# Chunk mask and two hat functions of a gathered spline convolution placed in PSUM

### What is the reference?

```python
def spline_basis(pseudo):            # degree-1 B-spline, 5 knots in each of 3 dimensions
    pos = pseudo * (KS - 1)
    i0 = jnp.clip(jnp.floor(pos), 0, KS - 2).astype(jnp.int32)
    frac = pos - i0
    basis = jnp.prod(jnp.where(combos[None] == 1, frac[:, None, :], 1.0 - frac[:, None, :]), axis=-1)
    idx = jnp.sum((i0[:, None, :] + combos[None]) * jnp.asarray(_STRIDES)[None, None, :], axis=-1)
    return (basis, idx)

def spline_conv(x, row, col, basis, idx, W, b):
    z = jnp.einsum('ni,kio->nko', x, W).reshape(N * K, Fout)
    gathered = z[col[:, None] * K + idx]
    msg = jnp.einsum('es,eso->eo', basis, gathered)
    out = jax.ops.segment_sum(msg, row, num_segments=N)
    deg = jax.ops.segment_sum(jnp.ones_like(msg[:, 0]), row, num_segments=N)
    return out / jnp.maximum(deg, 1.0)[:, None] + b
...
new_pseudo = jnp.clip(pseudo + t[col] - t[row], 0.0, 1.0)
basis2, idx2 = spline_basis(new_pseudo)
return spline_conv(x, row, col, basis2, idx2, conv_w, conv_b)
```

### What does the change do?

In the last spline, one more PSUM bank is taken. It holds the mask, copied once at the start, and the second and third hat functions. The minimum of the two ramps becomes two instructions: one for hats two and three, which writes PSUM, and one for the first hat, which writes SBUF as before. `pair` reads the second hat, `basis` the third and `spread` the mask from PSUM; their other operands and their outputs stay in SBUF. The other two spline stages compute as before.

```diff
@@ banks
         if self.near is not None:
             self.ps_shift = ps("ps_shift", [P, TB, 3])
+            vec = ps("ps_vec", [P, 512])
+            self.hats = vec[:, 0:TB * 10].rearrange("p (t d k) -> p t d k", d=2, k=5)
+            self.ps_mask = vec[:, TB * 10:TB * 10 + self.CR]
@@ begin_vector
         ch.step(nc.vector.memset(self.carry[:], 0.0))
+        if self.near is not None:
+            ch.step(nc.vector.tensor_copy(self.ps_mask, self.mask[:]))
@@ points
-        ch.step(nc.vector.tensor_tensor(up[:], up[:], down[:], ALU.min))
         v = up[:].rearrange("p (t d) k -> p t d k", d=3)
+        second, third = v[:, :, 1, :], v[:, :, 2, :]
+        if self.near is not None:
+            w = down[:].rearrange("p (t d) k -> p t d k", d=3)
+            ch.put(nc.vector.tensor_tensor(self.hats, v[:, :, 1:3, :], w[:, :, 1:3, :], ALU.min))
+            ch.step(nc.vector.tensor_tensor(v[:, :, 0, :], v[:, :, 0, :], w[:, :, 0, :], ALU.min))
+            second, third = self.hats[:, :, 0, :], self.hats[:, :, 1, :]
+        else:
+            ch.step(nc.vector.tensor_tensor(up[:], up[:], down[:], ALU.min))
         if self.fin > 1:
             ch.step(nc.vector.tensor_mul(self.pair[:].rearrange("p t (a b) -> p t a b", a=5),
-                                         v[:, :, 0, :].unsqueeze(3).to_broadcast(b55), v[:, :, 1, :].unsqueeze(2).to_broadcast(b55)))
+                                         v[:, :, 0, :].unsqueeze(3).to_broadcast(b55), second.unsqueeze(2).to_broadcast(b55)))
...
                 nc.vector.tensor_mul(self.basis[k][:].rearrange("p t (a b) -> p t a b", b=5),
                                      self.pair[:, ts, :].unsqueeze(3).to_broadcast(b255),
-                                     v[:, ts, 2, :].unsqueeze(2).to_broadcast(b255)).then_inc(self.bases, 1)
+                                     third[:, ts, :].unsqueeze(2).to_broadcast(b255)).then_inc(self.bases, 1)
@@ spread
+            mask = self.mask[:] if self.near is None else self.ps_mask
             nc.vector.tensor_mul(self.spread_to[s % 2][:], rows.unsqueeze(3).to_broadcast(bx),
-                                 self.mask[:].unsqueeze(1).unsqueeze(1).to_broadcast(bx)).then_inc(self.spreads, 1)
+                                 mask.unsqueeze(1).unsqueeze(1).to_broadcast(bx)).then_inc(self.spreads, 1)
```

More of the change, by code:

```diff
@@ L1211, in __init__ @@
         self.pos = sb("pos", [P, TB, 3])
+        self.hats = None
         self.up, self.down = sb("up", [P, TB * 3, 5]), sb("down", [P, TB * 3, 5])
```

### What did one profiled run look like?

How to read it: one execution, slowest core, us unless ns; L and a number is a source line. 1 busy time by engine, 2 the same in 40 slices (tenths; PEclk the granted TensorE clock), 3 DMA queues, 4 the chain that set the end, 5 groups by cost and what they waited for, 6 DMA issues and landing times. The chain is left out here.

```text
span 7645.4 us, 95068 instructions
## 1 busy us (share of the span) xinstructions
PE 4682.6 (61%) x31067; PEld 3402.3 (45%) x31067; DVE 4077.2 (53%) x8014; ACT 1655.9 (22%) x2811; POOL 4714.7 (62%) x4319
## 2 busy tenths in 40 slices
PE   5444443866467777776564467999992444444433
PEld 4444443655345555554442334555552333333322
DVE  7555554879655555555431306777763444444433
ACT  1111110138533333333220000000001222222211
POOL 2777775010177777777435045777765777777764
PEclk9999998679889999888777688999996777777766
DMA  4222220023422222226856491111111111111285
GB/s 77 71 75 73 75 75 17 22 85 159 130 48 50 49 49 49 49 49 43 35 28 215 133 323 36 37 37 37 37 33 23 18 17 17 17 18 17 17 14 14
DMA packets 417822, 452.80 MB, mean 59 GB/s; under 512 B 268446, under 2 KB 339903, under 8 KB 417356
## 3 DMA queue, kind: packets, MB, share of 16 engines
q0 software_dynamic: 137696, 130.26, 17.1%
q1 hardware_dynamic: 218712, 297.95, 12.5%
q10 hardware_dynamic: 61344, 23.69, 1.4%
HBM read 369.77 MB, written 82.19 MB: 59 GB/s over the span
## 5 line engine op out<-in xcount | busy, mean ns | idle before, releaser
L938 POOL DMA_INDIRECT at_far<-att_table,at_rec x1184 | 1387.7, 1172 | 838.9 <-DMA at_rec<-rec_r 400.7
L1497 POOL DMA_INDIRECT p_far<-table,p_rec x1184 | 1335.9, 1128 | 478.0 <-issue 360.2
L2092 PE MATMUL g_l_ps_sum<-g_l_row,g_l_of 128*128 128x400 f32 x3224 | 1085.1, 500 | 19.0 <-DVE g_l_of L2046 19.0
L533 POOL DMA_INDIRECT rec_r<-so_r_rec,so_r_place x806 | 835.6, 1037 | 245.5 <-issue 245.5
L2022 POOL DMA_INDIRECT g_l_got<-table,g_l_index x806 | 835.2, 1036 | 245.5 <-issue 245.5
L2092 PEld LDWEIGHTS g_l_ps_sum<-g_l_row,g_l_of 128*128 128x128 f32 x3224 | 613.4, 190 | 491.2 <-DVE g_l_of L2046 20.2
L1395 PE MATMUL p_ps_outer<-p_spread,p_basis 128*25 128x40 f32 (+1 forms) x4736 | 767.0, 342 | 76.8 <-DVE p_spread L1341 69.1
L1395 PEld LDWEIGHTS p_ps_outer<-p_spread,p_basis 128*25 128x25 f32 (+1 forms) x4736 | 653.7, 185 | 196.6 <-issue 93.9
L1395 PE MATMUL at_bank<-p_spread,p_basis 64*125 64x256 f32 x4736 | 627.5, 418 | 94.8 <-ACT p_outer L1450 94.8
L488 PE MATMUL so_r_look<-so_r_table,so_r_lo_t 128*128 128x26 f32 x1612 | 425.1, 435 | 311.1 <-DVE so_r_table L432 311.1
L1421 PE MATMUL p_ps_by_chunk<-p_fold,p_run 128*128 128x32 f32 x148 | 37.8, 395 | 929.2 <-DVE p_run L1351 929.2
(11 more groups left out here) (451 smaller groups left out, 6156.9 us busy)
## 6 DMA issues: line engine op xcount, KB each, us to landing
adjacent<-ad_by_chunk SPq DMA_DIRECT2D x74, 800.0 KB, 3.3
g_l_counts<-adjacent SPq DMA_DIRECT2D x74, 800.0 KB, 6.7
g_l1d_counts<-adjacent SPq DMA_DIRECT2D x74, 800.0 KB, 6.8
so_r_row<-pad_src SPq DMA_DIRECT2D x62, 832.0 KB, 6.2
so_r_low<-pad_lo_src SPq DMA_DIRECT2D x62, 416.0 KB, 4.7
at_far<-att_table,at_rec POOLq DMA_INDIRECT x1184
p_far<-table,p_rec POOLq DMA_INDIRECT x1184
rec_r<-so_r_rec,so_r_place POOLq DMA_INDIRECT x806
```

What stands on the lines that cost most here:

```text
L533: pool.indirect_dma_start(out=o.rec[:, :], out_offset=bass.IndirectOffsetOnAxis(ap=place[b][:, j:j + 1], axis=0), in_=rec[b][:, j, :], in_ ...
L938: pool.indirect_dma_start(out=far[b][:, t, :], out_offset=None, in_=g.att_table[:, :], in_offset=bass.IndirectOffsetOnAxis(ap=rec[b][:, t, ...
L1497: pool.indirect_dma_start(out=sl.far[b][:, t, :], out_offset=None, in_=table[:, :], in_offset=bass.IndirectOffsetOnAxis(ap=sl.rec[b][:, t, ...
L2092: last = nc.tensor.matmul(ps_sum[k][:], of4[b][:, j, :, :].rearrange("p k f -> p (k f)"), row1[b][:, j, k * COLS:(k + 1) * COLS], start=Fa ...
```

### What were the times without the change?

| | before |
|---|---|
| median of 3 runs | 7646.77 us (7642.71 to 7656.37) |
| profiled execution: its time, its span | 7647.28 us, 7645.4 us |
| granted TensorE clock, mean | 0.849 |
| busy over the span: GpSimd, TensorE, VectorE, ScalarE | 62%, 61%, 53%, 22% |
| gathers of the last spline (L1497) | 1184, 1335.9 us busy |
| GpSimd idle before them | 478.0 us, of which 360.2 us issue |
| VectorE idle before L1292, waiting for the gathers | 745.7 us, 37 times |
| 6800 to 7000 us: busy GpSimd, TensorE, VectorE, ScalarE | 157.04, 87.59, 81.30, 38.37 us of 200 |
| DMA busy in tenths, the last eight of 40 slices | 1 1 1 1 1 2 8 5 |

### Faster or slower?

Run time went down by 2.3%.

The median is 7470.5 us (7456.6 to 7483.1, 8 runs) against 7651.57 us before (7630.67 to 7668.94, 8 runs): a ratio of 0.9766, 95% interval [0.9751, 0.9781]. By the ratio that is 179 us less; the medians differ by 181. The profiled execution has a span of 7462.3 us, against 7645.4 us.

A forecast was written before the change was run, and what follows sets the result against it. The prediction took GpSimd's gathers, stalled by VectorE instructions, to bound the last spline except its last six blocks, which wait for transfers. 30 blocks x 6.0 us = 180 us; 7647 - 180 = 7467 us, range 7448 to 7515 us.

The forecast's parts named there:

- GpSimd's gathers pace the last spline: Last spline: each VectorE block starts when its 32 gathers have landed; 46.2 us per block, undisturbed gathers would take 39.9 us.
- The rival that a PSUM operand slows the long products by a tenth: Last spline: gathers aren't let through, each block waits 0.6 us longer, time about 7665 us; chance of slower 0.04.
- a gather waits until the running VectorE instruction ends: Last spline: gathers issued during basis products take 1.84 us, during spreads 1.97 us, instead of 0.94 us.
- one operand in PSUM lets it through: Basis products and all eight spreads with one PSUM operand no longer hold up gathers; about 5.9 us per block go.
- The prediction's only hint: The gather at 6225.81 us waits about until the spreads end at 6226.96 us, then runs usual length beside the PSUM-reading scan.
- 5.9 us of stall removed per block: Last spline: gathers' stall beside basis products and spreads goes; the block falls from 46.2 to about 40.2 us.
- 0.3 us left under the hat arithmetic: Last spline: some 0.3 us of stall per block stays, since the hat arithmetic still reads SBUF alone.
- the last six wait for their transfers: Last six blocks of the last spline, 54.8 us each, wait for DMA transfers, not GpSimd, and won't gain.
- The split minimum and the copy of the mask: Last spline: they add some tenths of a microsecond to VectorE, which idles 17 us and more per block.

### Why was the prediction right?

Predicted were 7467 us, in a range of 7448 to 7515 us; measured were 7470.5 us.

**What sets the end.** The prediction said that GpSimd's gathers pace the last spline, and not VectorE, which does the changed instructions. That held: the basis product takes 2.24 us before and 2.23 us after, the spread 1.22 us, VectorE's total is 4079 us instead of 4077, and yet the time fell by 179 us (ratio 0.9766). Between the starts of block 0 and block 30 a block went from 46.24 to 40.18 us; 30 of those 6.06 us are 182 us, of 183 us between the two traces. VectorE still waits for the gathers at each block, 570.6 us in all instead of 745.7. The rival that a PSUM operand slows the long products by a tenth fails by the same durations.

**Why the gathers were slow.** The prediction said that a gather waits until the running VectorE instruction ends if that one has two operands in SBUF, and that one operand in PSUM lets it through. This is the main cause of the measured gain, and it was shown: with the same instructions in the same order, and only the tile of mask and hats moved from PSUM back to SBUF, the kernel took as long as before the change (ratio 0.9999 [0.9989, 1.0008]) and gathers of 1.85 to 2.07 us stood again beside the basis products. With the mask alone in PSUM the gathers beside the spreads became 0.94 us and 103 us were gained; with the hats alone those beside the basis products did and 70 us were gained. The sum, 173 us, is about the whole change's, an estimated 178 us on the chip of those runs; by blocks, 3.77 and 2.29 us make the whole change's 6.06 us. So neither the split minimum nor an interplay of the stalls matters. The Trainium skill, "SBUF — State Buffer", section "Who interferes with whom", says that a VectorE instruction with two SBUF inputs contends with a GpSimd instruction that reads SBUF, and that one with at most one SBUF input outside the two-port modes doesn't. This case's traces agree, 1.85 to 2.07 us beside two SBUF operands against 0.94 us beside one. The runs don't tell which access of the gather it is that waits.

**The evidence for it in the trace of before.** The prediction's only hint that a PSUM operand lets a gather through was the scan, which reads PSUM: a gather that had waited for the spreads ran on beside it without a second wait. The conclusion was right, but the hint didn't carry it. In the same block a gather begins at 6221.51 us, waits for the first of the two basis products (6220.30 us and an estimated 2.24 us, so until 6222.54), and ends at 6223.35 us. Its last 0.81 us run beside the second product, which reads two SBUF operands, and there is no second wait there either. So a gather that has waited once runs on beside either kind, and before the change not one gather of the last spline begins beside the scan. What the prediction named did not tell that PSUM would help; that this step came out was luck, as far as its evidence goes. In the trace after, 22 gathers do begin beside the scan, and none takes more than 0.95 us.

**The size.** Predicted were 5.9 us of stall removed per block and 0.3 us left under the hat arithmetic, and a block of 40.2 us (46.2 - 5.9 would be 40.3; the sum of the forecast took 6.0). Of 6.2 us of stretch per block before, up to block 30, 3.8 stood under the spreads, 2.0 under the basis products, 0.2 under the product of two hats (`pair`) and some 0.2 under the positions and hat arithmetic (sums of each gather's excess over 0.944 us, by the VectorE instruction that it met). After, 0.16 us per block is left: the stretch under `pair`, which also got an operand from PSUM, went too. The block came out at 40.18 us.

**The term that kept the gain from being larger.** Thirty-seven blocks of 6.06 us would have been 224 us. The prediction counted thirty, since the last six wait for their transfers at 54.8 us each. They did so after as well, 54.8 us each, with the DMA engines 90% busy at 14 GB/s. Why these transfers are slow, the prediction didn't say. A run of the changed kernel showed it: the indices of all empty slots name one row of the table. With them spread over 64 rows the six blocks took 40.3 us each, against 53.2 us on the same chip with one row, and the kernel 7270 us, in one run on a chip where the kernel before took 7614 us and the change alone an estimated 7436 us (7614 x 0.9766). That the last blocks hold nothing but empty slots was not counted; it is read from this.

**The added work.** The split minimum and the copy of the mask were said to cost nothing, since VectorE idled 17 us and more before each block. After, it still idles 11 to 15 us before each block up to the thirtieth, so that slack was not used up.

### What carries over to other kernels?

When GpSimd's gathers set the pace, look at how long one takes beside each VectorE instruction and not only at VectorE's share: here a long elementwise instruction with two SBUF operands stretched them, and moving its smaller, broadcast operand to a free PSUM bank paid although VectorE gained nothing. Sum the stretch by the instruction that it meets, count only the blocks that the gathers really pace, and look for a stretch where the DMA is busy at low GB/s: there the gain stops. Take as a hint only a gather that begins beside the instruction in question, not one that has already waited for another. Don't let all empty slots point at one row.

### What did the runs show of the hardware?

A gather's wait lies near its start. This one, before the change, began 0.03 us before the basis products and wasn't stretched beside them, nor were they (2.23 to 2.24 us, all of them):

```profile
6220.27 0.94 POOL L1497 DMA_INDIRECT p_far<-table,p_rec  x1 [0.30 <-issue]
```

One that had to wait ends 0.81 to 0.82 us after the end of the basis product or spread that it waited for: in the kernel with the mask alone in PSUM the first of two products ends at an estimated 6169.97 us (6167.73 + 2.24), and the gather that waited for it at 6170.79 us. So by estimate it waits in about the first 0.13 of its 0.94 us. The short hat instructions, some 0.65 us and still with two SBUF operands, hold a gather up too: in the trace after, eleven gathers before block 30 begin 0.24 us into the first of them and take 1.24 us. They cost only 0.16 us per block because most gathers beside them, 65 of 102 in all, begin within 0.06 us of the start of one, and those aren't stretched.

In the last six blocks, whose gathers by the reading above fetch one and the same row of 140 bytes 128 times, a gather takes 54.8 / 32 = 1.71 us with the DMA engines 90% busy. From 64 rows the transfers keep up with GpSimd's 1.25 us per gather at a share of 0.12. The one row cost this stage 78 us in its last six blocks on the same chip (319 us with the tile in SBUF, 242 us with spread indices), and in the page it shows mainly in the DMA's busy tenths.
